# Attention with a fused feed-forward layer: three bursts of four key tiles in a batch's step instead of four bursts of three

## The chip, the cores and the metric

The kernel runs on one core of one Trainium2 chip. The time is that of the device in microseconds (us), from launch to the end of the program on this core. All times below are in us unless marked ns. Engines: TensorE (PE, with its weight loads as PEld), VectorE (DVE), ScalarE (ACT), GpSimd (POOL) and SyncE (SP), which only issues transfers here.

## What is computed

32 batches of 56 queries attend to 1500 keys each, in 16 heads of 8 columns, and a small feed-forward layer follows. Cut to what matters (the expert's gate is fixed, so one expert is left):

```python
def xattn(key, value, query):          # key = value = ctx, query = layernorm(x)
    k = split_heads(key @ Wk + bk)
    v = split_heads(value @ Wv + bv)
    q = split_heads(query @ Wq + bq)
    scores = einsum('bhqd,bhkd->bhqk', q, k) / sqrt(8)
    attn = softmax(scores, axis=-1)
    y = einsum('bhqk,bhkd->bhqd', attn, v)
    return merge_heads(y) @ Wo + bo
x = x + xattn(ctx, ctx, layernorm(x))   # x: 32 x 56 x 128, ctx: 32 x 1500 x 128
x = x + ffn(layernorm(x))               # 128 -> 256 -> 128, relu
```

## The kernel before

**Stages.** The 1500 keys of a batch are 12 tiles of 125 keys. A function `step(b)` is written once for each engine, and each engine runs it for b = -1 to 31 (steps 2 to 29 in a loop on the compute engines). In step b three batches are at work: batch b has its scores, exponents and products with V; batch b+1 gets its V and the maxima for its softmax; batch b+2 has its context transposed and projected to K. The sums of batch b-1 are inverted and its result is stored.

**Instructions on TensorE.** A *half score* (`score`, L498) is two matmuls of 224 columns for one key tile and half of the heads; there are 24 a step, alternating between two PSUM banks, so half score n waits until ScalarE has taken the exponent (`exponent`, L665) of half score n-2. A *maximum* (`score_max`, L467) scores 500 keys for two heads; VectorE reduces it (`reduce_max`, L843). There are 24 a step, rotating over three banks, so maximum n waits for reduction n-3. A *burst* (`attend`, L513) multiplies the exponents of `ST` key tiles with V in four column strips. The context passes in three *units* of 500 keys: `transpose_ctx` (L428) to `store_ctx_t` on ScalarE (L680); GpSimd splits it in a high and a low part (`split_ctx`, c_hi and c_lo, L317 and L320); `project_k` (L443 to L446) multiplies; ScalarE keeps the high part (`store_k_hi`, L688), VectorE the rest (`store_k_lo`, L861). `project_v` (L455) makes V of four tiles, and ScalarE copies it (`store_v`, L674).

**Banks that are shared.** Units 0, 1 and 2 of K go to banks B, A, B; the V products all go to bank A; the turned sums (`turn_sums`, L522) and the spread inverse (`spread_inverse`, L530) go to B. Hence these waits on TensorE: the V product of unit 0 for `k_lo` of unit 1, `turn_sums` for `k_lo` of unit 2.

**The order by hand.** A step is cut in `SLOTS` slots of `SU = 2 * ST` half scores, and a burst stands ahead of half score 2 of each slot: in the first slot the last tiles of batch b-1, then those scored one slot before. EARLY stands for the place ahead of half score 4 of a slot, LATE for the place behind its last. `T_AT`, `K_AT` and `V_AT` say at which place which units are transposed, projected to K and to V. `MX_COUNTS` has a row for each slot and a column for each entry of `MX_PLACES`: how many maxima are issued there. VectorE reduces in the same order; `K_LO_AT` says ahead of which reduction of a slot `k_lo` of which unit stands. In the last slot the sequence on TensorE ends in the shift of the softmax: VectorE's `split_shift` (L849 to L855) after reduction 23, `shift_rows` on TensorE (L474), three copies on VectorE (L883) and one on ScalarE (L710), for which half score 0 of the next step waits. ScalarE stores at the same places (`stores`). An engine works through its own list in order, so whatever stands behind a wait stands too.

**Ring.** The exponents of six tiles have room in `probs` (`RING`). `in_first` marks work that only the first step, b = -1, has at a place: queries of the first quarter on TensorE and ScalarE, and the root of the variance on ScalarE. `O_AT` puts the projection of finished attention rows in the last step.

**Transfers.** SyncE repacks K into `k_pack` in two parts; GpSimd opens a gate for each (L364) when `k_lo` is stored and enough of batch b has been scored. GpSimd issues the repacking of the queries (L356) behind the last split.

Of the kernel before, what the change touches and what calls it, by code (L numbers as in the profile page):

```python
# [42 lines left out]
def xattn_ffn_kernel(nc, x, ctx, Wk, bk, Wv, bv, Wq, bq, Wo, bo, W1, b1, W2, b2, out):  # L43
# [26 lines left out]
    assert KT * KP == SK and KP <= 128 and TT * 128 == TOK and NQ * QC == TOK and B % 2 == 0  # L70


    ST = 3
    SLOTS = KT // ST
    SU = 2 * ST
    LAST = SLOTS - 1
    RING = 2 * ST
    EARLY, LATE = 0, 1
    T_AT = {(0, EARLY): (0, 1), (0, LATE): (2,)}
    K_AT = {(1, EARLY): (0,), (1, LATE): (1,), (2, EARLY): (2,)}  # L80
    V_AT = {(2, LATE): (0,), (LAST, EARLY): (1,), (LAST, LATE): (2,)}


    MX_PLACES = (1, "sums", "attend", 2, 3, "early", 4, 5, "late")
    MX_COUNTS = ((0, 0, 0, 1, 1, 1, 1, 1, 1), (1, 0, 1, 1, 1, 0, 1, 1, 1), (1, 0, 1, 1, 1, 1, 1, 1, 0),
                 (1, 1, 1, 1, 0, 0, 0, 0, 0))
    MX_FIRST = [sum(sum(c) for c in MX_COUNTS[:s]) for s in range(SLOTS + 1)]
    assert MX_FIRST[-1] == MX
    K_LO_AT = {(1, 5): 0, (2, 0): 1, (2, 5): 2}
    O_AT = {0: 0, 1: 1, 2: 2}  # L90
    PARTS = ((0, 2), (2, UN))
    CTX_PARTS = ((0, 112), (112, KP))
# [2 lines left out]
    with ExitStack() as es:  # L95
# [104 lines left out]
        def inside(b, d=0):  # L200

            return not isinstance(b.n, int) or 0 <= b.n + d < B
# [166 lines left out]
        def _(pe):  # L369
# [32 lines left out]
            def project_rows(n, bank):  # L402

                lo, hi = TB[n]
                pe.wait_ge(attn_stored, -(-128 * hi // SQ))
                if n == 2:
                    pe.wait_ge(x1_stored, 1)
                for t in range(lo, hi):
                    last = mm(ps[:, bank, D * (t - lo):D * (t - lo) + D], attn_flat[:, 128 * t:128 * t + 128], wo_sb[:],
                              start=True, stop=True)  # L410
                last.then_inc(o_projected, 1)
# [122 lines left out]
            def step(b, in_first=lambda: None):  # L534
                bm, b1_, b2_ = b.plus(-1), b.plus(1), b.plus(2)

                def maxima(slot, place):
                    if inside(b, 1):
                        at = MX_PLACES.index(place)
                        first = MX_FIRST[slot] + sum(MX_COUNTS[slot][:at])  # L540
                        for n in range(first, first + MX_COUNTS[slot][at]):
                            score_max(b1_, n)

                def products(slot, when):
                    if inside(b, 2):
                        for u in T_AT.get((slot, when), ()):
                            transpose_ctx(b, b2_, u)
                        for u in K_AT.get((slot, when), ()):
                            project_k(b, b2_, u)
                    if inside(b, 1):  # L550
                        for u in V_AT.get((slot, when), ()):
                            project_v(b, b1_, u)

                for slot in range(SLOTS):
                    for n in range(SU):
                        if n == (2 if inside(b, 1) else 4):
                            maxima(slot, "sums")
                            if slot == LAST and inside(b, -1):
                                if inside(b, 2):
                                    pe.wait_ge(k_lo_stored, UN * (b2_.n + 1))  # L560
                                turn_sums(bm)
                            maxima(slot, "attend")

                            for t in range(ST):
                                if slot == 0 and inside(b, -1):
                                    attend(bm, KT - ST + t)
                                elif slot and inside(b):
                                    attend(b, ST * (slot - 1) + t)
                        if n == 4:
                            maxima(slot, "early")  # L570
                            products(slot, EARLY)
                            if slot in O_AT and inside(b) and not inside(b, 1):
                                project_rows(O_AT[slot], PROJ_BANK[O_AT[slot]])
                        if n in MX_PLACES:
                            maxima(slot, n)
                        if slot == LAST and n == 5 and inside(b, 1):
                            shift_rows(b1_)
                        if inside(b):
                            score(b, SU * slot + n)
                    if slot == LAST and inside(b, -1):  # L580
                        spread_inverse(bm)
                    products(slot, LATE)
                    maxima(slot, "late")
                    if slot == 1:
                        in_first()
# [37 lines left out]
            late = len(TB) - 1  # L623
# [16 lines left out]
        def _(act):  # L640
# [19 lines left out]
            def exponent(b, n):  # L660
                t, half = n // 2, n % 2
                act.wait_ge(scored, 2 * KT * b.n + n + 1)
                if inside(b, -1) or t >= RING:
                    act.wait_ge(av_done, KT * b.n + t - RING + 1)
                nc.scalar.activation(probs[0:KP, 2 * (t % RING) + half], ps[0:KP, score_banks(b)[n % len(score_banks(b))], 0:HALF], ACT.Exp,  # L665
                                     scale=SCALE).then_inc(exped, 1)
# [24 lines left out]
            def step(b, in_first=lambda slot: None):  # L691
                b1_, b2_ = b.plus(1), b.plus(2)
                def stores(slot, when):
                    if inside(b, 2):
                        for u in T_AT.get((slot, when), ()):
                            store_ctx_t(b, b2_, u)
                        for u in K_AT.get((slot, when), ()):
                            store_k_hi(b, b2_, u)
                    if inside(b, 1):
                        for u in V_AT.get((slot, when), ()):  # L700
                            store_v(b, b1_, u)

                for slot in range(SLOTS):
                    for n in range(SU):
                        if n == 4:
                            stores(slot, EARLY)
                        if slot == LAST and n == 4 and inside(b, 1):
                            act.wait_ge(shift_rowed, b1_.n + 1)
                            for c in SHIFT_PIECES[1]:
                                copy(*shift_copy(b1_, c)).then_inc(shift_stored[1], 1)  # L710
                        if inside(b):
                            exponent(b, SU * slot + n)
                    stores(slot, LATE)
                    in_first(slot)

            def before_queries(slot):
                if slot == 0:
# [33 lines left out]
            early = TB[-1][0]  # L751
# [206 lines left out]
```

## Time and profile before

| | |
|---|---|
| median of 3 runs (lowest to highest) | 827.49 us (827.2 to 828.79) |
| the profiled execution, its span | 831.67 us, 829.9 us |
| mean granted clock of TensorE in it | 0.988 of full speed |
| TensorE busy | 804.4 us, 97% |
| VectorE busy | 679.4 us, 82% |
| ScalarE busy | 549.1 us, 66% |
| GpSimd busy | 435.6 us, 52% |
| the largest group on TensorE: maxima (L467) | 323.6 us, 768 of them |
| P·V (L513) | 173.7 us, 6144 instructions |

A busy share is the union of an engine's records. Matmuls overlap in the records, and their ends are modelled; how long one holds TensorE is read from the distance of two starts. A timeline row merges equal instructions that follow each other and gives the first one's start and the time to the last one's end.

### The profile page before, as it was taken

The page shows a single profiled execution, that of the slowest core. Times are in us where ns is not written, and L with a number is a line of the kernel's source. Part 1 is how long each engine was busy: PE and PEld are TensorE (multiplying, and loading weights), DVE is VectorE, ACT ScalarE, POOL GpSimd, SP SyncE. Part 2 cuts the span into 40 slices and gives each one's busy share as a digit, 9 for nine tenths or more (in the row PEclk, how much of TensorE's full clock was granted, in tenths as well). Part 3 has the DMA queues.
Part 4 walks back from the last instruction along what each step waited for, and adds up shares of the span by engine and source line. Part 5 has one row for each costly group of instructions (what it writes and reads, how often), then busy time and mean ns, then how long its engine had stood idle before and what let it go on. Part 6 is the DMA issues. An engine that isn't in the chain of part 4 may idle for free.

```text
span 829.9 us, 29922 instructions
## 1 busy us (share of the span) xinstructions
PE 804.4 (97%) x10221; PEld 682.5 (82%) x10221; DVE 679.4 (82%) x1322; ACT 549.1 (66%) x1116; POOL 435.6 (52%) x692
## 2 busy tenths in 40 slices
PE   4789999999999999999999999999999999999997
PEld 2468888888888888888888888888888888888875
DVE  5678888888888888888888888888888888888865
ACT  3347666767676667767676767676767676766673
POOL 7755555654456566545565655455566544565000
PEclk9789999999999999999999999999999999999999
DMA  7565665556555655665665556656655565555201
GB/s 162 148 164 119 154 152 145 135 140 156 133 148 133 163 132 133 151 157 129 149 149 140 135 133 142 154 143 149 149 136 131 145 156 132 149 131 127 49 3 44
DMA packets 59487, 112.11 MB, mean 135 GB/s; under 512 B 20258, under 2 KB 43172, under 8 KB 59460
## 3 DMA queue, kind: packets, MB, share of 16 engines
q1 hardware_dynamic: 47172, 100.72, 50.1%
q0 software_dynamic: 12288, 11.03, 5.4%
q8 instruction: 16, 0.26, 0.2%
q14 instruction: 11, 0.09, 0.0%
HBM read 26.02 MB, written 0.92 MB: 32 GB/s over the span
## 4 chain that ended last, share of the span: by engine, by line
PE 95%; DVE 3%; DMA 1%; ACT 1%; issue 0%; SPq 0%; ACTq 0%
PE ps L467 25%; PE ps L498 21%; PE ps L513 20%; PE ps L455 10%; PE ps L428 5%; PE ps L443 3%; PE ps L444 3%; PE ps L446 2%; PE ps L474 1%; DVE mx L843 1%; PE ps L522 1%; PE ps L610 1%; PE ps L618 1%; DMA ctx_rows<-in_ctx_dram 1%; PE ps L530 1%; PE ps L385 1%
## 5 line engine op out<-in xcount | busy, mean ns | idle before, releaser
L843 DVE TENSOR_REDUCE mx<-ps 112x1 f32<-112x500 f32 x768 | 474.7, 670 | 42.3 <-PE ps L467 37.1
L665 ACT ACTIVATE probs<-ps 125x448 f32<-125x448 f32 x768 | 378.2, 551 | 198.1 <-PE ps L498 196.6
L467 PE MATMUL ps<-k_pack,q_mx 96*112 96x500 f32 x768 | 323.6, 424 | 2.7 <-DVE mx L843 1.9
L498 PEld LDWEIGHTS ps<-q_pack,k_pack 128*125 128x125 f32 x1536 | 262.1, 188 | 35.8 <-issue 6.2
L498 PE MATMUL ps<-q_pack,k_pack 128*125 128x224 f32 x1536 | 289.3, 278 | 1.6 <-DVE q_pack L883 0.4
L356 POOL DMA_DIRECT2D q_mx<-q_diag x384 | 189.7, 502 | 7.0 <-issue 6.3
L513 PE MATMUL ps<-probs,v_ext 125*32 125x112 f32 (+1 forms) x6144 | 173.7, 261 | 0.0
L467 PEld LDWEIGHTS ps<-k_pack,q_mx 96*112 96x112 f32 x768 | 136.0, 178 | 39.4 <-DVE mx L843 17.8
L513 PEld LDWEIGHTS ps<-probs,v_ext 125*32 125x32 f32 (+1 forms) x6144 | 141.3, 104 | 26.4 <-issue 15.0
L332 POOL CAST q_pack<-q_mx 96x896 fp32r<-96x896 f32 x32 | 29.7, 929 | 209.1 <-PE ps L498 203.7
L320 POOL TENSOR_TENSOR c_lo<-ctx_t,c_hi 128x500 fp32r<-128x500 f32 x93 | 117.0, 1258 | 17.1 <-POOL c_hi L317 16.9
L317 POOL CAST c_hi<-ctx_t 128x500 fp32r<-128x500 f32 x93 | 55.8, 600 | 94.8 <-ACT ctx_t L680 84.3
L455 PE MATMUL ps<-wv_sb,ctx_t 128*125 128x128 f32 x768 | 101.2, 275 | 0.0
L455 PEld LDWEIGHTS ps<-wv_sb,ctx_t 128*125 128x125 f32 x768 | 92.5, 189 | 0.3
L688 ACT ACTIVATE k_hi<-ps,bk_sb 128x500 fp32r<-128x500 f32 x96 | 65.5, 682 | 27.8 <-PE ps L446 26.3
L861 DVE SCALAR_TENSOR_TENSOR k_lo<-ps,bk_sb,k_hi 128x500 fp32r<-128x500 f32 x96 | 70.5, 734 | 15.4 <-ACT k_hi L688 13.5
L674 ACT COPY v_ext<-ps 125x512 f32<-125x512 f32 x96 | 56.3, 587 | 12.9 <-PE ps L455 11.4
L680 ACT COPY ctx_t<-ps 128x500 f32<-128x500 f32 x96 | 53.3, 588 | 15.0 <-PE ps L428 11.3
L428 PE MATMUL ps<-ident,ctx_rows 125*128 125x125 f32 x384 | 53.9, 278 | 4.7 <-DMA ctx_rows<-in_ctx_dram 4.7
L883 DVE CAST q_pack<-ps 32x224 fp32r<-32x224 f32 x96 | 37.1, 387 | 18.8 <-PE ps L474 16.7
L428 PEld LDWEIGHTS ps<-ident,ctx_rows 125*128 125x128 f32 x384 | 45.6, 145 | 8.3 <-issue 5.7
L822 DVE COPY acc_sb<-ps 128x224 f32<-128x224 f32 x32 | 12.5, 392 | 35.7 <-PE ps L513 35.7
(86 smaller groups left out, 472.6 us busy)
## 6 DMA issues: line engine op xcount, KB each, us to landing
k_pack<-k_hi SPq DMA_DIRECT2D x256, 125.0 KB, 2.4
ctx_rows<-in_ctx_dram SPq DMA_DIRECT2D x32, 672.0 KB
k_pack<-k_lo SPq DMA_DIRECT2D x128, 125.0 KB, 2.4
k_pack<-k_hi SPq DMA_DIRECT2D x256, 62.5 KB, 2.0
q_mx<-q_diag POOLq DMA_DIRECT2D x384, 28.0 KB, 1.7
k_pack<-k_lo SPq DMA_DIRECT2D x128, 62.5 KB, 2.0
ctx_rows<-in_ctx_dram SPq DMA_DIRECT2D x32, 78.0 KB
x_sb<-in_x_dram SPq DMA_DIRECT2D x1, 896.0 KB, 5.7
```

The lines of the kernel that those rows point to most:

```text
L320: nc.gpsimd.tensor_tensor(c_lo[:, cols], ctx_t[:, b2_.par, cols], c_hi[:, cols].bitcast(F32), ALU.subtract).then_inc(c_lo_made, 1)
L356: pool.dma_start(q_mx[R * term:R * term + R, b2_.par, g].bitcast(F32), q_diag[R * g:R * g + R, part].rearrange("p i q -> p (i q)").bitcast ...
L428: last = nc.tensor.transpose(ps[:, bank, KP * s:KP * s + KP], ctx_rows[:, b2_.par, UT * u + s], ident[0:KP, 0:KP])
L455: last = mm(ps[0:KP, V_UNIT[u], D * s:D * s + D], ctx_t[:, b1_.par, KP * t:KP * t + KP], wv_sb[:], start=True, stop=True)
L467: mm(ps[0:PC, X_BANK[n % len(X_BANK)], 0:UC], q_mx[:, b1_.par, p // 2, PC * (p % 2):PC * (p % 2) + PC], k_pack[0:3 * R, b1_.par, p // 2, U ...
L498: last = mm(ps[0:KP, banks[n % len(banks)], GC * g:GC * g + GC], k_pack[:, b.par, 2 * half + g, KP * t:KP * t + KP], q_pack[:, b.par, 2 * ...
L513: last = mm(ps[R * j:R * j + hi - lo, O_BANK, PC * i:PC * i + PC], v_ext[:, b.par, t, j, lo:hi], probs[0:KP, 2 * (t % RING) + j // 2, GC * ...
L665: nc.scalar.activation(probs[0:KP, 2 * (t % RING) + half], ps[0:KP, score_banks(b)[n % len(score_banks(b))], 0:HALF], ACT.Exp, scale=SCALE ...
L674: copy(dst, src).then_inc(v_stored, 1)
L688: nc.scalar.activation(k_hi[:, UC * u:UC * u + UC], ps[:, K_UNIT[u], 0:UC], ACT.Identity, bias=bk_sb[:]).then_inc(k_hi_stored, 1)
L843: vec.tensor_reduce(mx[:, n % PAIRS, n // PAIRS:n // PAIRS + 1], ps[0:PC, X_BANK[n % len(X_BANK)], 0:UC], AX.X, ALU.max).then_inc(max_redu ...
L861: vec.scalar_tensor_tensor(k_lo[:, cols], ps[:, K_UNIT[u], 0:UC], bk_sb[:], k_hi[:, cols].bitcast(F32), ALU.add, ALU.subtract).then_inc(k_ ...
```

## The change

`ST` becomes 4, so that a step has three slots of eight half scores, and a burst has four tiles. The ring stays at six tiles. A slot has a third place for products and stores, MIDDLE, ahead of its half score 6, and the tables are written anew: 9, 10 and 5 maxima in the three slots. The shift stands at half score 6 of the last slot, and on ScalarE the first step's root of the variance moves ahead of the LATE stores of slot 0. Of the tables the diff shows those of `k_lo` and of K.

```diff
-    ST = 3
+    ST = 4
...
-    RING = 2 * ST
-    EARLY, LATE = 0, 1
+    RING = 6
+    EARLY, MIDDLE, LATE = 0, 1, 2
...
-    K_AT = {(1, EARLY): (0,), (1, LATE): (1,), (2, EARLY): (2,)}
-    V_AT = {(2, LATE): (0,), (LAST, EARLY): (1,), (LAST, LATE): (2,)}
+    K_AT = {(0, LATE): (0,), (1, EARLY): (1,), (1, MIDDLE): (2,)}
+    V_AT = {(1, LATE): (0,), (LAST, EARLY): (1,), (LAST, LATE): (2,)}
...
-    K_LO_AT = {(1, 5): 0, (2, 0): 1, (2, 5): 2}
+    K_LO_AT = {(1, 2): 0, (1, 7): 1, (LAST, 0): 2}
...
+                        if n == 6:
+                            maxima(slot, "middle")
+                            products(slot, MIDDLE)
                         if n in MX_PLACES:
                             maxima(slot, n)
-                        if slot == LAST and n == 5 and inside(b, 1):
+                        if slot == LAST and n == 6 and inside(b, 1):
                             shift_rows(b1_)
...
-                        if slot == LAST and n == 4 and inside(b, 1):
+                        if n == 6:
+                            stores(slot, MIDDLE)
+                        if slot == LAST and n == 6 and inside(b, 1):
                             act.wait_ge(shift_rowed, b1_.n + 1)
...
+                    if slot == 0:
+                        in_first(slot)
                     stores(slot, LATE)
-                    in_first(slot)
+                    if slot:
+                        in_first(slot)
```

The order of the instructions is shown at three places, all of step 1, the last one ahead of the loop. In these rows `mx` is a reduction's result, `ps` is PSUM.

VectorE's whole list of that step up to the inverted sums (L827 before, L835 now), before:

```order
L822 COPY acc_sb<-ps 128x224
L843 TENSOR_REDUCE mx<-ps 112x1 x11
L861 SCALAR_TENSOR_TENSOR k_lo<-ps,bk_sb,k_hi 128x500
L843 TENSOR_REDUCE mx<-ps 112x1 x2
L861 SCALAR_TENSOR_TENSOR k_lo<-ps,bk_sb,k_hi 128x500
L843 TENSOR_REDUCE mx<-ps 112x1 x5
L861 SCALAR_TENSOR_TENSOR k_lo<-ps,bk_sb,k_hi 128x500
L843 TENSOR_REDUCE mx<-ps 112x1 x5
L827 RECIPROCAL inv_sum<-ps 112x8
```

and after the change:

```order
L830 COPY acc_sb<-ps 128x224
L851 TENSOR_REDUCE mx<-ps 112x1 x11
L869 SCALAR_TENSOR_TENSOR k_lo<-ps,bk_sb,k_hi 128x500
L851 TENSOR_REDUCE mx<-ps 112x1 x5
L869 SCALAR_TENSOR_TENSOR k_lo<-ps,bk_sb,k_hi 128x500
L851 TENSOR_REDUCE mx<-ps 112x1 x3
L869 SCALAR_TENSOR_TENSOR k_lo<-ps,bk_sb,k_hi 128x500
L851 TENSOR_REDUCE mx<-ps 112x1 x3
L835 RECIPROCAL inv_sum<-ps 112x8
```

`k_lo` of unit 2 stood behind 18 reductions and stands behind 19, with 3 instead of 5 between it and the inverted sums; `k_lo` of unit 1 moved from behind 13 to behind 16.

TensorE from the V product of unit 0 (L455) to `turn_sums` (L522) and the maximum behind it, before:

```order
L455 MATMUL ps<-wv_sb,ctx_t 125x128 x4
L498 MATMUL ps<-q_pack,k_pack 125x224 x2
L467 MATMUL ps<-k_pack,q_mx 112x500
L498 MATMUL ps<-q_pack,k_pack 125x224 x2
L467 MATMUL ps<-k_pack,q_mx 112x500
L522 MATMUL ps<-ident,acc_sb 112x128 x2
L467 MATMUL ps<-k_pack,q_mx 112x500
```

and after the change:

```order
L455 MATMUL ps<-wv_sb,ctx_t 125x128 x4
L467 MATMUL ps<-k_pack,q_mx 112x500
L498 MATMUL ps<-q_pack,k_pack 125x224 x2
L467 MATMUL ps<-k_pack,q_mx 112x500
L498 MATMUL ps<-q_pack,k_pack 125x224 x2
L467 MATMUL ps<-k_pack,q_mx 112x500
L522 MATMUL ps<-ident,acc_sb 112x128 x2
L467 MATMUL ps<-k_pack,q_mx 112x500
```

Three maxima (18, 19 and 20) now stand between the V product and the sums; before there were two (20 and 21).

TensorE at the end of the step, from the V product of unit 1 through the shift (L474) and the spread inverse (L530) to the last V product, before:

```order
L455 MATMUL ps<-wv_sb,ctx_t 125x128 x4
L498 MATMUL ps<-q_pack,k_pack 125x224 x2
L474 MATMUL ps<-ident_r,shift 128x112 x2
L498 MATMUL ps<-q_pack,k_pack 125x224 x2
L530 MATMUL ps<-ident,inv_mask 128x112 x2
L455 MATMUL ps<-wv_sb,ctx_t 125x128 x4
```

and after the change:

```order
L455 MATMUL ps<-wv_sb,ctx_t 125x128 x4
L498 MATMUL ps<-q_pack,k_pack 125x224 x4
L474 MATMUL ps<-ident_r,shift 128x112 x2
L498 MATMUL ps<-q_pack,k_pack 125x224 x4
L530 MATMUL ps<-ident,inv_mask 128x112 x2
L455 MATMUL ps<-wv_sb,ctx_t 125x128 x4
```

Two half scores stand on each side of the shift where there was one.

## Rows read from the trace of the kernel before

**Rows 1.** The page: busy time by engine, and TensorE's clock in 40 slices.

```profile
PE 804.4 (97%) x10221; PEld 682.5 (82%) x10221; DVE 679.4 (82%) x1322; ACT 549.1 (66%) x1116; POOL 435.6 (52%) x692
...
PEclk9789999999999999999999999999999999999999
```

**Rows 2.** Timeline of TensorE, a burst (start, us, engine, line, operation); windows opened inside it.

```profile
297.68 1.36 PE L513 MATMUL ps<-probs,v_ext 125*32 125x112 f32 x48
...
298.09 0.95 PE L513 MATMUL ps<-probs,v_ext 125*32 125x112 f32 x32
...
298.47 0.57 PE L513 MATMUL ps<-probs,v_ext 125*32 125x112 f32 x16
298.97 0.49 PE L467 MATMUL ps<-k_pack,q_mx 96*112 96x500 f32 x1
299.29 0.38 PE L498 MATMUL ps<-q_pack,k_pack 128*125 128x224 f32 x2
```

**Rows 3.** Timeline ahead of the third burst of the same step, TensorE and VectorE.

```profile
302.53 0.67 DVE L843 TENSOR_REDUCE mx<-ps 112x1 f32<-112x500 f32 x1
...
302.89 0.38 PE L498 MATMUL ps<-q_pack,k_pack 128*125 128x224 f32 x2
303.25 0.48 PE L467 MATMUL ps<-k_pack,q_mx 96*112 96x500 f32 x1
303.66 0.30 PE L513 MATMUL ps<-probs,v_ext 125*32 125x112 f32 x4
```

**Rows 4.** Timeline of TensorE ahead of the turned sums.

```profile
309.05 0.38 PE L498 MATMUL ps<-q_pack,k_pack 128*125 128x224 f32 x2
309.27 0.40 PE L467 MATMUL ps<-k_pack,q_mx 96*112 96x500 f32 x1
309.50 0.38 PE L522 MATMUL ps<-ident,acc_sb 128*112 128x128 f32 x2
```

**Rows 5.** Timeline of VectorE, reductions and k_lo.

```profile
299.49 1.26 DVE L843 TENSOR_REDUCE mx<-ps 112x1 f32<-112x500 f32 x2 [0.75 <-PE ps L467]
...
303.70 0.73 DVE L861 SCALAR_TENSOR_TENSOR k_lo<-ps,bk_sb,k_hi 128x500 fp32r<-128x500 f32 x1
304.35 3.01 DVE L843 TENSOR_REDUCE mx<-ps 112x1 f32<-112x500 f32 x5
```

**Rows 6.** Timeline of TensorE at the end of the step and the seam.

```profile
312.16 1.05 PE L455 MATMUL ps<-wv_sb,ctx_t 128*125 128x128 f32 x8
312.96 0.46 PE L498 MATMUL ps<-q_pack,k_pack 128*125 128x224 f32 x2
...
313.57 0.44 PE L498 MATMUL ps<-q_pack,k_pack 128*125 128x224 f32 x2
313.84 0.36 PE L530 MATMUL ps<-ident,inv_mask 112*128 112x112 f32 x2
314.04 1.05 PE L455 MATMUL ps<-wv_sb,ctx_t 128*125 128x128 f32 x8
315.12 0.58 PE L498 MATMUL ps<-q_pack,k_pack 128*125 128x224 f32 x3
```

**Rows 7.** Timeline of ScalarE, copies of V and exponents.

```profile
308.81 0.59 ACT L674 COPY v_ext<-ps 125x512 f32<-125x512 f32 x1 [0.22 <-PE ps L455]
309.29 0.99 ACT L665 ACTIVATE probs<-ps 125x448 f32<-125x448 f32 x2
...
313.25 0.59 ACT L674 COPY v_ext<-ps 125x512 f32<-125x512 f32 x1
```

**Rows 8.** Timeline of GpSimd, the low part of unit 0.

```profile
296.54 1.26 POOL L320 TENSOR_TENSOR c_lo<-ctx_t,c_hi 128x500 fp32r<-128x500 f32 x1 [0.19 <-POOL c_hi L317]
```

**Rows 9.** Timeline of the first step, VectorE and TensorE.

```profile
16.10 1.49 DVE L861 SCALAR_TENSOR_TENSOR k_lo<-ps,bk_sb,k_hi 128x500 fp32r<-128x500 f32 x2 [0.24 <-ACT k_hi L688]
...
18.21 1.00 PE L439 MATMUL ps<-ctx_t,wk_sb 128*128 128x500 f32 x2
```

**Rows 10.** Busy time of a stretch of the last step (length, each engine, clock, transfers).

```profile
802.30:804.17 1.87, 1.87 (x17) 1.39 (x20) 1.84 (x9) 1.73 (x5) 0.00 (x0) 1.00 0.00 0
```

More of the change, by code:

```diff
@@ L76, in xattn_ffn_kernel @@
     LAST = SLOTS - 1
-    RING = 2 * ST
-    EARLY, LATE = 0, 1
-    T_AT = {(0, EARLY): (0, 1), (0, LATE): (2,)}
-    K_AT = {(1, EARLY): (0,), (1, LATE): (1,), (2, EARLY): (2,)}
-    V_AT = {(2, LATE): (0,), (LAST, EARLY): (1,), (LAST, LATE): (2,)}
-    MX_PLACES = (1, "sums", "attend", 2, 3, "early", 4, 5, "late")
-    MX_COUNTS = ((0, 0, 0, 1, 1, 1, 1, 1, 1), (1, 0, 1, 1, 1, 0, 1, 1, 1), (1, 0, 1, 1, 1, 1, 1, 1, 0),
-                 (1, 1, 1, 1, 0, 0, 0, 0, 0))
+    RING = 6
+    EARLY, MIDDLE, LATE = 0, 1, 2
+    T_AT = {(0, EARLY): (0, 1), (0, MIDDLE): (2,)}
+    K_AT = {(0, LATE): (0,), (1, EARLY): (1,), (1, MIDDLE): (2,)}
+    V_AT = {(1, LATE): (0,), (LAST, EARLY): (1,), (LAST, LATE): (2,)}
+    MX_PLACES = (1, "sums", "attend", 2, 3, "early", 4, 5, "middle", 6, 7, "late")
+    MX_COUNTS = ((0, 0, 0, 1, 1, 1, 1, 1, 1, 1, 1, 1), (1, 0, 1, 1, 1, 1, 1, 1, 0, 1, 1, 1),
+                 (1, 1, 1, 1, 1, 0, 0, 0, 0, 0, 0, 0))
     MX_FIRST = [sum(sum(c) for c in MX_COUNTS[:s]) for s in range(SLOTS + 1)]
     assert MX_FIRST[-1] == MX
-    K_LO_AT = {(1, 5): 0, (2, 0): 1, (2, 5): 2}
+    K_LO_AT = {(1, 2): 0, (1, 7): 1, (LAST, 0): 2}
     O_AT = {0: 0, 1: 1, 2: 2}
```

## The prediction

> **What bounds the kernel now.** I read the busy shares first. TensorE works 97% of the span, and its clock stands at the full level from the third fortieth on [rows 1], so a step (one batch through the three pipelined stages) is as long as TensorE's list of matmuls plus the few places where it stands. What counts is therefore the distance from one TensorE start to the next, not the duration of a record, since matmuls overlap. In plain stretches a maximum takes 0.23 and the two matmuls of a half score 0.22 [rows 4]. Three places are dearer. A burst of P·V has edges; a TensorE instruction that waits for another engine pays the wait and then 0.09 more, because its weights are not loaded ahead (the waiting maximum lasts 0.48 instead of 0.40 [rows 3, 4]); and at the seam between steps the first score stands for the shift. I number the maxima 0 to 23 and the half scores 0 to 23 of a step.
>
> **What goes: one burst.** The burst in [rows 2] lasts 298.97 - 297.68 = 1.29 to the next start. Its second and third key tiles begin 0.38 apart, so three tiles take 1.14 and 0.15 is fixed. The maximum behind it takes 0.32 (299.29 - 298.97) instead of 0.23: 0.09. The twelve tiles stay, so four bursts becoming three removes one set of edges. Which set? The third burst before had a maximum ahead of it that stood for VectorE (score at 302.89, maximum at 303.25: 0.36 instead of 0.22, so 0.14) and a late entry (303.66 - 303.25 = 0.41 instead of 0.23, so 0.18) [rows 3]. With these it cost 0.14 + 0.18 + 0.15 + 0.09 = 0.56; without the wait and its consequence an edge is worth only about 0.33. Ahead of the new second burst three K matmuls give VectorE time to catch up, so I take 0.55, and 0.33 for the other end.
>
> **What is added at the place of the sums.** `turn_sums` writes the bank that K of unit 2 was projected into, so TensorE waits there for `k_lo` of that unit. Before, VectorE had done it long ahead. Now it stands in VectorE's list behind maximum 18, and maximum 18 is the "late" one, issued by TensorE only after the V product of unit 0. Count from TensorE's start of maximum 18. VectorE starts to reduce it 0.52 later (298.97 in [rows 2], 299.49 in [rows 5]); two reductions take 1.26 and one 0.67 [rows 3, 5], so the next operation starts 0.59 on; `k_lo` lasts 0.73 [rows 5]; TensorE starts 0.05 after that (the reduction from 302.53 for 0.67 ends at 303.20, the waiting maximum starts at 303.25 [rows 3]). That is 1.89. TensorE itself needs 0.32 + 0.22 + 0.23 + 0.22 + 0.23 = 1.22 for maximum 18, score 16, maximum 19, score 17 and maximum 20. It stands 0.67, and 0.09 for the unloaded weights: **0.76 a step**. Queued behind it are maximum 21 and the last burst, so everything moves.
>
> The rows show reductions starting 0.59 apart although each lasts 0.67, and `k_lo` starts 0.65 ahead of the next reduction [rows 5]. The Trainium skill, in "VectorE: DVE Perf Modes", section "The DRAIN you can't avoid", has the next VectorE operation start only when the pipe has emptied; by that the wait would be 0.08 longer and the total some 2.3 us higher, and the trace does not agree, so the measured distance stands.
>
> **What is added at the end of the step.** The V product of unit 1 now stands ahead of score 20 instead of score 22, and four scores follow it with only the shift between them. ScalarE copies V first and then takes exponents 20 and 21, and scores 22 and 23 need their banks. From the start of the V product: copy at 313.25 - 312.16 = 1.09 [rows 6, 7]; exponent 0.48 after the copy, two exponents 0.99 together [rows 7], so one lasts about 0.55 and they are 0.44 apart; hop 0.05 as above. Score 22 starts at 1.09 + 0.48 + 0.55 + 0.05 = 2.17, score 23 at 2.61. Then 0.27 + 0.09 to the spreading, 0.20 to the last V product, 0.80 to the next step's first score [rows 6]: 3.97. Before, the same stretch took 315.12 - 312.16 = 2.96 [rows 6]; two half scores (0.44) come into it from elsewhere, so it compares with 3.40: **+0.57 a step**. This already counts what is won: the first score stood 315.12 - 314.04 - 0.80 = 0.28 for the shift, and now the shift rows are done two scores earlier, so that wait is covered. The wait of the shift itself for maximum 23 is covered by the wait for exponent 20.
>
> **What costs nothing.** K of unit 0 now stands ahead of the second burst. TensorE has the same work up to there as before, so its three matmuls would start at about 297.59, 297.82 and 298.05, and the third needs `c_lo`, which GpSimd ends at 296.54 + 1.26 = 297.80 [rows 8]: 0.2 to spare. If that cover is gone it costs up to 0.1 a step. The transfers of k_pack and q_mx are issued by the same gates or earlier ones and are read a step later.
>
> **Outside the repeated steps.** At the start K of unit 2 is moved ahead of the first queries and must wait for `k_lo` of unit 0, which VectorE starts at 16.10 (two take 1.49); its two matmuls take about 0.9 (1.00 recorded) [rows 9], so queries begin some 1.8 late and all behind them too. The first full step saves a burst and has no sums: I take +1.3 for both. In the last step the third group of attention rows used to be added between bursts; now it comes after the last `store_attn` and VectorE's 1.87 for it (802.30 to 804.17, 1.84 busy [rows 10]) stand ahead of the last copy of the accumulator; less some slack, and with longer bursts for ScalarE, +2.0. Step 30, without `turn_sums`' wait: +0.3.
>
> **The sum.** Per step -0.55 + 0.76 + 0.57 = +0.78. Steps 1 to 29: 29 x 0.78 = 22.6. With 1.3 + 2.0 + 0.3 it is +26.2. The profiled execution took 831.67 (span 829.9): 857.9. The median of the runs shown is 827.49, 4.2 less: **853.7**. Ends of the unknown: per step 0.52 (none of the three 0.09 for unloaded weights) to 1.00 (a burst worth 0.33), and 1 to 6 outside: 843.6 to 862.5.
>
> **Rivals.**
> *VectorE late at the V product of unit 0.* It writes the bank of K unit 1 and waits for `k_lo` 1. From maximum 14 TensorE needs 2.49 to get there (four maxima and four scores at 0.23 and 0.22, three K matmuls of the same 500 columns at 0.23 each); VectorE, with reductions 14 and 15 and `k_lo`, 0.52 + 1.18 + 0.73 + 0.05 = 2.48. There is nothing to spare; with the lag of 0.14 that [rows 3] show and 0.09 for weights it is 0.23 x 29 = 6.7 more: 860.4. For it: `k_lo` 1 moves from behind 13 reductions to behind 16, while the V product moves ahead by two half scores.
> *One of the two waits is not there,* since some other delay has already covered it: without the sums' 0.76 about 831, without the end's (0.87 against the same list unhindered) about 828. Against: both follow from the order of one queue, with nothing between to hide them.
> *Faster: TensorE works on past a waiting instruction,* at the sums and at score 22. Then only the edges (0.55) and the old wait of the first score (0.28 and 0.03 at the shift) count: -0.86 x 29 + 3.6 = -21, 806. It decides where the new waits add up to under 0.74 a step. Against it: in [rows 3] the burst behind the waiting maximum starts only after it.
> *The clock falls.* The page's digits show a lower clock in the second and third fortieth, where TensorE stands often, and none after [rows 1]. Were a third of each step, 8 us of work, done at 1.2 instead of 2.4 GHz, it would take 8 x 29 = 232 more: some 1086. The Trainium skill, "TensorE: Matmul & The Clock Gate", section "A second HAM failure mode: psum-queue depth-cycling", tells of short idle times between groups of matmuls that make the clock swing; the waits of the kernel before have not done that in the steady part.
>
> **How the numbers follow.** Forecast 0.75, VectorE late 0.14, one wait missing 0.05 (0.03 of it no change), faster 0.03, clock 0.03. About 0.2% can be told from no change by this measurement. The range 844 to 864 takes in the forecast's own ends and the first rival. Faster 0.03, same 0.03, slower 0.94.
>
> **What would show it.** In the profile after: three bursts a step of about 1.67; at `turn_sums` TensorE stands about 0.7 for VectorE's `k_lo`, 29 times; scores 22 and 23 stand for ScalarE, none for the shift copies; and steps 0.78 longer from one shift to the next. It is wrong if `k_lo` of unit 2 ends ahead of maximum 20, if V's copy does not hold exponent 20, or if the removed edges are worth over 1.3 us.

## The result, and the profile after

| | before | after |
|---|---|---|
| median (lowest to highest) | 827.68 us (827.2 to 828.79), 4 runs | 855.0 us (854.71 to 856.7), 4 runs |
| ratio of after to before, with its 95% interval | | 1.0332 [1.0314, 1.035] |
| the profiled execution, its span | 831.67, 829.9 | 854.71, 853.0 |
| mean granted clock of TensorE in it | 0.988 | 0.990 |
| TensorE busy | 804.4, 97% | 800.5, 94% |

The changed kernel is 3.3% slower. TensorE is busy 4 us less in a span 23 us longer: that is the first thing to see in the page of the changed kernel, against [rows 1]. Its clock has the same digits after the first slices.

```profile
PE 800.5 (94%) x10221; PEld 680.2 (80%) x10221; DVE 676.5 (79%) x1322; ACT 552.7 (65%) x1116; POOL 434.7 (51%) x692
...
PEclk9889999999999999999999999999999999999999
```

The timeline of TensorE in the changed kernel at the three places that the prediction costs: a burst, the turned sums, the end of the step with the seam (start, us, engine, line, operation; in brackets the idle time ahead and who ended it).

```profile
305.50 1.74 PE L513 MATMUL ps<-probs,v_ext 125*32 125x112 f32 x64
307.17 0.48 PE L467 MATMUL ps<-k_pack,q_mx 96*112 96x500 f32 x1
307.49 0.38 PE L498 MATMUL ps<-q_pack,k_pack 128*125 128x224 f32 x2
...
312.33 0.47 PE L467 MATMUL ps<-k_pack,q_mx 96*112 96x500 f32 x1
...
313.29 0.39 PE L467 MATMUL ps<-k_pack,q_mx 96*112 96x500 f32 x1
314.29 0.42 PE L522 MATMUL ps<-ident,acc_sb 128*112 128x128 f32 x2 [0.60 <-DVE k_lo L869]
314.47 0.47 PE L467 MATMUL ps<-k_pack,q_mx 96*112 96x500 f32 x1
...
317.51 1.04 PE L455 MATMUL ps<-wv_sb,ctx_t 128*125 128x128 f32 x8
318.31 0.67 PE L498 MATMUL ps<-q_pack,k_pack 128*125 128x224 f32 x4
319.00 0.43 PE L474 MATMUL ps<-ident_r,shift 112*128 112x112 f32 x2
319.68 0.92 PE L498 MATMUL ps<-q_pack,k_pack 128*125 128x224 f32 x4 [0.24 <-ACT probs L668]
320.43 0.36 PE L530 MATMUL ps<-ident,inv_mask 112*128 112x112 f32 x2
320.62 1.05 PE L455 MATMUL ps<-wv_sb,ctx_t 128*125 128x128 f32 x8
321.43 0.67 PE L498 MATMUL ps<-q_pack,k_pack 128*125 128x224 f32 x4
322.03 1.72 PE L513 MATMUL ps<-probs,v_ext 125*32 125x112 f32 x61
```

Against [rows 2], a burst of four tiles takes 307.17 - 305.50 = 1.67 instead of 1.29 for three, and the maximum behind it 0.32 as before. Against [rows 4], the sums start 314.29 - 313.29 = 1.00 after the maximum ahead of them instead of 0.23. Against [rows 6], the stretch from the V product of unit 1 to the first score of the next step takes 321.43 - 317.51 = 3.92, with two half scores more, instead of 2.96; the first score follows 0.81 after the last V product instead of 1.08, so it no longer stands for the shift.

VectorE and ScalarE of the changed kernel at the last two of these places, as two timelines:

```profile
312.83 0.68 DVE L851 TENSOR_REDUCE mx<-ps 112x1 f32<-112x500 f32 x1 [0.28 <-PE ps L467]
313.43 0.73 DVE L869 SCALAR_TENSOR_TENSOR k_lo<-ps,bk_sb,k_hi 128x500 fp32r<-128x500 f32 x1
```

```profile
318.59 0.59 ACT L677 COPY v_ext<-ps 125x512 f32<-125x512 f32 x1 [0.27 <-PE ps L455]
319.07 0.99 ACT L668 ACTIVATE probs<-ps 125x448 f32<-125x448 f32 x2
```

Maximum 18 starts at 312.33, its reduction 0.50 later, `k_lo` 0.60 after that; the sums start 0.13 after the 314.16 at which `k_lo` ends. The waits of the changed kernel (engine, line, awaited engine: total, times, longest) have these two in every step; the second is that of the weight loads of a half score:

```profile
PE ps L522 <- DVE k_lo L869: 16.3, 29, 0.6
...
PEld ps L498 <- ACT probs L668: 12.3, 34, 0.4
```

**The step as a whole.** From one shift to the next a step takes 23.89 in the trace of before and 24.59 after (means of steps 2 to 29): +0.70. The profiled executions differ by 854.71 - 831.67 = 23.0: 28 x 0.70 = 19.6 in those steps, 0.3, 0.7 and 0.7 in steps 0, 1 and 30, 3.2 behind the last shift (41.5 instead of 38.3 to the end of TensorE's work), and -1.5 ahead of the first one.

### The profile page after: what moved, and what is told of

It is laid out like the page before. It is cut to its first block, busy times and chain, and to the rows that moved or that the text cites. A ratio compares the mean times of both kernels' runs of the same rounds, so it can differ in the third digit from the quotient of the medians.

```text
span 853.0 us, 29936 instructions
## 1 busy us (share of the span) xinstructions
PE 800.5 (94%) x10221; PEld 680.2 (80%) x10221; DVE 676.5 (79%) x1322; ACT 552.7 (65%) x1116; POOL 434.7 (51%) x692
## 4 chain that ended last, share of the span: by engine, by line
PE 86%; DVE 6%; issue 3%; ACT 3%; DMA 1%; SPq 0%; ACTq 0%; DVEq 0%
PE ps L467 20%; PE ps L498 19%; PE ps L513 19%; PE ps L455 10%; PE ps L428 5%; DVE k_lo L869 3%; PE ps L443 2%; PE ps L444 2%; PE ps L446 2%; DVE mx L851 2%; ACT probs L668 2%; PE ps L522 2%; PE ps L613 1%; DMA ctx_rows<-in_ctx_dram 1%; PE ps L621 1%
## 5 line engine op out<-in xcount | busy, mean ns | idle before, releaser
L851 DVE TENSOR_REDUCE mx<-ps 112x1 f32<-112x500 f32 x768 | 473.1, 672 | 50.2 <-PE ps L467 43.4
L467 PE MATMUL ps<-k_pack,q_mx 96*112 96x500 f32 x768 | 319.8, 418 | 2.6 <-DVE mx L851 1.4
L498 PEld LDWEIGHTS ps<-q_pack,k_pack 128*125 128x125 f32 x1536 | 266.8, 188 | 45.1 <-ACT probs L668 12.3
L513 PE MATMUL ps<-probs,v_ext 125*32 125x112 f32 (+1 forms) x6144 | 167.1, 261 | 0.0
L455 PE MATMUL ps<-wv_sb,ctx_t 128*125 128x128 f32 x768 | 102.2, 276 | 0.7 <-DVE k_lo L869 0.7
L455 PEld LDWEIGHTS ps<-wv_sb,ctx_t 128*125 128x125 f32 x768 | 92.2, 189 | 1.1 <-DVE k_lo L869 1.1
L830 DVE COPY acc_sb<-ps 128x224 f32<-128x224 f32 x32 | 12.5, 391 | 62.7 <-PE ps L513 62.7
L683 ACT COPY ctx_t<-ps 128x500 f32<-128x500 f32 x96 | 52.3, 578 | 14.2 <-PE ps L428 10.4
```

The costliest lines, as they stand in the source:

```text
L455: last = mm(ps[0:KP, V_UNIT[u], D * s:D * s + D], ctx_t[:, b1_.par, KP * t:KP * t + KP], wv_sb[:], start=True, stop=True)
L467: mm(ps[0:PC, X_BANK[n % len(X_BANK)], 0:UC], q_mx[:, b1_.par, p // 2, PC * (p % 2):PC * (p % 2) + PC], k_pack[0:3 * R, b1_.par, p // 2, U ...
L498: last = mm(ps[0:KP, banks[n % len(banks)], GC * g:GC * g + GC], k_pack[:, b.par, 2 * half + g, KP * t:KP * t + KP], q_pack[:, b.par, 2 * ...
L513: last = mm(ps[R * j:R * j + hi - lo, O_BANK, PC * i:PC * i + PC], v_ext[:, b.par, t, j, lo:hi], probs[0:KP, 2 * (t % RING) + j // 2, GC * ...
L851: vec.tensor_reduce(mx[:, n % PAIRS, n // PAIRS:n // PAIRS + 1], ps[0:PC, X_BANK[n % len(X_BANK)], 0:UC], AX.X, ALU.max).then_inc(max_redu ...
```

## The experiments

All medians stand beside runs of the kernel before on the same chip: 827.99 for the first four, 827.89 for the others, which were run on another chip. A *step* is always the mean distance of shifts in steps 2 to 29, and kernel 4 is that of experiment 4, and so on.

**1. Taking away the wait at the sums (e1_klo).** In the changed kernel, `k_lo` of unit 2 is done ahead of reduction 18 instead of behind it.

```diff
-    K_LO_AT = {(1, 2): 0, (1, 7): 1, (LAST, 0): 2}
+    K_LO_AT = {(1, 2): 0, (1, 7): 1, (1, 9): 2}
```

> The changed kernel with one entry of VectorE's table moved: k_lo of unit 2 stands ahead of reduction 18 instead of behind it. Theory (the wait of the turned sums is real time on TensorE's path): the wait of 0.69 to 0.76 a step goes, 29 times, less some 0.1 that maximum 21 may now wait, so 855.0 falls by 17 to 21, to 834 to 838, and the step to about 24.0. Rival (the wait only takes the place of a later one, at the shift or at the seam): 850 or more, with that later wait longer by as much.

Measured: 838.88 (838.28 to 840.22), 1.013 [1.0104, 1.0155] of before; 16.1 less than the changed kernel, just short of what was expected, and a step of 24.01. The timeline of its TensorE at the sums:

```profile
308.81 0.39 PE L467 MATMUL ps<-k_pack,q_mx 96*112 96x500 f32 x1
309.04 0.38 PE L522 MATMUL ps<-ident,acc_sb 128*112 128x128 f32 x2
309.35 0.48 PE L467 MATMUL ps<-k_pack,q_mx 96*112 96x500 f32 x1
```

The sums now follow the maximum after 0.23. But the maximum behind them comes 0.31 after the sums instead of 0.18 and is longer in its record (0.48): now it is this one that waits for VectorE. So 0.13 of what is won comes back as another wait (0.12 in the mean of the steps), and a step is 0.58 shorter. That the wait for `k_lo` is a cause, and some 16 us of the loss, is shown.

**2. Taking V's copy out of the way of the exponents (e2_copy).** On ScalarE alone, the copy of unit 1 moves behind exponent 21; TensorE's order stays.

```diff
+    V_COPY_AT = {(1, LATE): (0,), (LAST, MIDDLE): (1,), (LAST, LATE): (2,)}
...
-                        for u in V_AT.get((slot, when), ()):
+                        for u in V_COPY_AT.get((slot, when), ()):
                             store_v(b, b1_, u)
```

> The changed kernel with ScalarE's copy of V unit 1 moved behind exponents 20 and 21; TensorE's and VectorE's lists are untouched. Theory A (as predicted: the copy holds exponent 20, and that holds scores 22 and 23): most of the 0.57 a step at the end goes, 855 falls by 12 to 25, to 830 to 843. Theory B (four half scores in a row on two banks run at the pace of the way from score to exponent and back, whoever stands ahead of it): score 20 is only issued 0.8 behind the start of the V product, its exponent can end no earlier than about 0.4 + 0.05 + 0.55 later, so scores 22 and 23 still wait for all but about 0.1 to 0.25; 855 falls by 0 to 4, to 851 to 855.

Measured: 860.85 (860.15 to 861.96), 1.0397 [1.0371, 1.0422]: 6 slower than the changed kernel, with a step of 24.73. TensorE and then ScalarE at the end of a step:

```profile
318.92 1.04 PE L456 MATMUL ps<-wv_sb,ctx_t 128*125 128x128 f32 x8
319.72 0.67 PE L499 MATMUL ps<-q_pack,k_pack 128*125 128x224 f32 x4
320.41 0.43 PE L475 MATMUL ps<-ident_r,shift 112*128 112x112 f32 x2
320.89 0.92 PE L499 MATMUL ps<-q_pack,k_pack 128*125 128x224 f32 x4
...
321.84 1.10 PE L456 MATMUL ps<-wv_sb,ctx_t 128*125 128x128 f32 x8
322.73 0.92 PE L499 MATMUL ps<-q_pack,k_pack 128*125 128x224 f32 x4
323.57 1.17 PE L514 MATMUL ps<-probs,v_ext 125*32 125x112 f32 x40
```

```profile
320.29 0.98 ACT L669 ACTIVATE probs<-ps 125x448 f32<-125x448 f32 x2 [0.55 <-PE ps L499]
321.15 0.59 ACT L678 COPY v_ext<-ps 125x512 f32<-125x512 f32 x1
321.77 0.34 ACT L716 CAST q_pack<-ps 32x224 fp32r<-32x224 f32 x1
322.13 0.98 ACT L669 ACTIVATE probs<-ps 125x448 f32<-125x448 f32 x2
```

Exponent 20 now waits for its score alone, and score 22 still starts 1.17 after score 20 (320.89 - 319.72), where the changed kernel has 1.37 and the list without waits for exponents would need 0.96 (0.69 to the shift, 0.27 behind it, as experiment 3 shows). The copy was worth 0.20 of the 0.41 for which score 22 stood, no more. And the copy must go somewhere: it now holds exponents 22 and 23, which start 1.24 after score 22, and the next step's first two scores stand for them (0.89 from the last V product to the first, 0.84 for the two, instead of 0.81 and 0.60). 0.32 lost against 0.20 won makes 0.12 of the 0.14 by which a step is longer. The time lies outside both expected ranges, since neither theory asked where the copy would go. "V's copy holds exponent 20" falls as the cause of most of the loss.

**3. Other banks for the last two half scores (e3_banks).** TensorE's order and ScalarE's stay as in the changed kernel; half scores 22 and 23 go to two banks of the maxima's group and needn't wait for exponents 20 and 21.

```diff
+        def score_bank(b, n):
+            if inside(b, 1) and n >= 2 * KT - 2:
+                return X_BANK[n - 2 * KT + 3]
+            return score_banks(b)[n % len(score_banks(b))]
...
-                if inside(b, 1) and (inside(b, -1) or n >= 2):
+                if inside(b, 1) and n >= 2 * KT - 2:
+                    pass
+                elif inside(b, 1) and n < 2:
+                    if inside(b, -1):
+                        pe.wait_ge(exped, 2 * KT * b.n + n - 3)
+                elif inside(b, 1):
                     pe.wait_ge(exped, 2 * KT * b.n + n - 1)
```

> The changed kernel with half scores 22 and 23 of each step but the last in two of the banks of the maxima, which are free by then, so that they wait for no exponent; the sums' wait stays. Both theories on the end of the step: 0.5 to 0.6 a step goes, 30 steps, 855 falls by 15 to 18, to 837 to 840, and scores 22 and 23 follow the shift without a stand. Rival (the end of the step is bound by the shift's own chain over VectorE): within 4 of 855, with the first score of the next step standing for the shift copies instead.

Measured: 839.35 (836.86 to 840.33), 1.0125 [1.0095, 1.0155]: 15.7 less than the changed kernel, with a step of 23.99, 0.59 shorter. TensorE at the end of a step:

```profile
336.78 1.04 PE L460 MATMUL ps<-wv_sb,ctx_t 128*125 128x128 f32 x8
337.58 0.67 PE L508 MATMUL ps<-q_pack,k_pack 128*125 128x224 f32 x4
338.27 0.43 PE L479 MATMUL ps<-ident_r,shift 112*128 112x112 f32 x2
338.54 0.65 PE L508 MATMUL ps<-q_pack,k_pack 128*125 128x224 f32 x4
...
339.22 1.05 PE L460 MATMUL ps<-wv_sb,ctx_t 128*125 128x128 f32 x8
340.09 0.69 PE L508 MATMUL ps<-q_pack,k_pack 128*125 128x224 f32 x4
```

Score 22 follows the shift after 0.27 and the stretch takes 340.09 - 336.78 = 3.31 instead of 3.92. The copy is still ahead of exponent 20. So the stand came from four half scores in a row on two banks: the third needs the first's exponent, whether or not a copy stands ahead of that.

**4. Both (e4_klo_banks).** Experiments 1 and 3 in one kernel.

> Both edits, k_lo of unit 2 ahead of reduction 18 and half scores 22 and 23 in banks of the maxima. If both waits are on the path and independent, the gains add up: 855 less 17 to 21 less 15 to 18, 816 to 823, below the kernel before by 0.5 to 1.4%: the edges of the removed burst (0.55 a step, 16) less what start and end of the kernel lost. If one wait hides behind the other: 830 or more.

Measured: 821.73 (820.19 to 825.12), 0.9927 [0.9904, 0.995]: 33.3 less than the changed kernel, where 16.1 + 15.7 = 31.8 would be the plain sum. A step takes 23.41, 0.48 less than before. This is what three bursts give when neither new wait is there. Two smaller ones are left: from score 20 to score 22 it takes 0.96, of which 0.18 are a stand at the shift (kernel 6 takes 0.78), and 0.09 go at the maximum behind the sums (0.31 instead of the 0.22 of the kernel before).

**5. Cutting the bursts (e5_edges).** In kernel 4 each burst of four is cut in two of two with one maximum and one half score between them, so the edges of three bursts come back; the rest of the lists is unchanged.

```diff
+                def burst(slot, first, last):
+                    for t in range(first, last):
+                        if slot == 0 and inside(b, -1):
+                            attend(bm, KT - ST + t)
+                        elif slot and inside(b):
+                            attend(b, ST * (slot - 1) + t)
...
-                            for t in range(ST):
...
+                            burst(slot, 0, ST // 2)
+                        if n == (3 if inside(b, 1) else 4):
+                            burst(slot, ST // 2, ST)
```

> The kernel with both edits (k_lo of unit 2 ahead of reduction 18, half scores 22 and 23 in banks of the maxima), and each burst of four tiles cut in two of two tiles, ahead of half scores 2 and 3: six bursts a step, the same products. Theory (a burst has edges worth 0.27 to 0.33 whatever its length): three more edges a step are 0.8 to 1.0, 31 times, so 821.7 rises by 25 to 31, to 847 to 853. Rival (edges cost nothing, what the three bursts won was the old third burst's wait for VectorE): 820 to 826.

Measured: 847.59 (846.01 to 849.74), 1.0239 [1.022, 1.0258]; 25.9 more than kernel 4, and a step 0.845 longer, 0.28 for each burst. That is not the whole edge, since the stand at the shift shrinks at the same time: from score 20 to the shift it takes 0.55 instead of 0.69. With these 0.14 three more bursts cost 0.99, 0.33 for one that waits for nothing. The timeline of TensorE around one of the cuts:

```profile
344.97 0.97 PE L523 MATMUL ps<-probs,v_ext 125*32 125x112 f32 x32
345.87 0.48 PE L472 MATMUL ps<-k_pack,q_mx 96*112 96x500 f32 x1
346.19 0.38 PE L508 MATMUL ps<-q_pack,k_pack 128*125 128x224 f32 x2
346.50 0.97 PE L523 MATMUL ps<-probs,v_ext 125*32 125x112 f32 x32
347.40 0.48 PE L472 MATMUL ps<-k_pack,q_mx 96*112 96x500 f32 x1
```

Two tiles take 0.90 (345.87 - 344.97), four take 1.67 (305.50 to 307.17 above): 0.385 a tile and 0.13 fixed. The maximum behind adds 0.09 (0.32), and the score ahead of a burst takes 0.31 instead of 0.22: the three parts of an edge are 0.13, 0.09 and 0.09, 0.31 in this place.

**6. The tables in another order (e6_tables).** Kernel 4 with the maxima and `k_lo` spread so that less waits for VectorE, and the edit of experiment 7.

```diff
-    MX_COUNTS = ((0, 0, 0, 1, 1, 1, 1, 1, 1, 1, 1, 1), (1, 0, 1, 1, 1, 1, 1, 1, 0, 1, 1, 1),
-                 (1, 1, 1, 1, 1, 0, 0, 0, 0, 0, 0, 0))
+    MX_COUNTS = ((0, 0, 0, 2, 1, 1, 1, 1, 1, 1, 1, 1), (0, 2, 1, 1, 2, 0, 1, 0, 1, 1, 1, 0),
+                 (1, 2, 0, 1, 0, 0, 0, 0, 0, 0, 0, 0))
...
-    K_LO_AT = {(1, 2): 0, (1, 7): 1, (1, 9): 2}
+    K_LO_AT = {(1, 3): 0, (1, 7): 1, (1, 9): 2}
```

> The kernel with both edits, and three more: maxima 10, 10 and 4 by slot with other places, k_lo of units 0, 1 and 2 ahead of reductions 13, 17 and 19, and the last step's third group of attention rows added ahead of the last store_attn. With the last maximum of the step one place earlier the shift is ready before TensorE reaches it, so the stand of 0.1 to 0.2 there goes and that of maximum 21 shrinks: 0.2 a step, 6 us, and 1 to 2 at the end: 813 to 816, 1.5% below the kernel before. If VectorE cannot follow the denser maxima of the first two slots, waits of maxima appear there and it stays at 820 or more.

Measured: 816.39 (813.43 to 818.36), 0.985 [0.9827, 0.9873]. It is the fastest of all here, but its step is 23.37, only 0.045 below that of kernel 7, where 0.2 was expected. The stand at the shift did go: from score 20 to score 22 it takes 0.78 instead of 0.96. Most of that is lost again elsewhere in the step; the weight loads of the maxima, for one, now wait 14.3 us in all for VectorE instead of 9.9. So 28 x 0.045 = 1.3 of the 2.3 by which it beats kernel 7 lie in these steps, and the rest was not followed.

**7. The end of the program (e7_tail).** Kernel 4 with VectorE's third group of attention rows, in the last step, ahead of that step's `store_attn`.

```diff
-                    if slot == LAST and inside(b, -1):
-                        store_attn(bm)
                     if inside(b) and not inside(b, 1):
...
                             add_attention(O_AT[slot])
+                    if slot == LAST and inside(b, -1):
+                        store_attn(bm)
```

> The kernel with both edits, and in the last step alone VectorE adds the third group of attention rows ahead of the last store_attn instead of behind it. Theory (that work, 1.87, stood ahead of the last copy of the accumulator): from the last shift to the end of TensorE's work 1 to 2 less than the 41.6 of the kernel with both edits, so 820 to 821. Rival (other work is late there anyway): no difference in that distance.

Measured: 818.71 (817.52 to 819.87), 0.989 [0.9875, 0.9905]; 3.0 less than kernel 4, and 39.0 instead of 41.6 from the last shift to the end. In the changed kernel, VectorE works on the rows (L908) and the variance behind them ahead of the accumulator (L830), and TensorE's last sums (L522) and the layer behind them (L600) stand. Its VectorE, its TensorE, and TensorE of kernel 7 (lines 532 and 610 are the same two):

```profile
828.05 0.69 DVE L908 TENSOR_TENSOR x_sb<-ps,x_sb 128x512 f32<-128x512 f32 x1
...
829.84 0.36 DVE L830 COPY acc_sb<-ps 128x224 f32<-128x224 f32 x1
```

```profile
830.34 0.40 PE L522 MATMUL ps<-ident,acc_sb 128*112 128x128 f32 x2 [1.55 <-DVE acc_sb L830]
833.07 0.86 PE L600 MATMUL ps<-ident,probs 128*128 128x128 f32 x4 [2.32 <-DVE probs L793]
```

```profile
795.54 0.40 PE L532 MATMUL ps<-ident,acc_sb 128*112 128x128 f32 x2 [0.74 <-DVE acc_sb L840]
797.25 1.11 PE L610 MATMUL ps<-ident,probs 128*128 128x128 f32 x4 [1.30 <-DVE probs L803]
```

The sums' stand falls by 0.8, and the layer's by another 1.0 (in kernel 4 the two are 1.55 and 2.33, as in the changed kernel): the rows delayed what comes after the sums as well. The other 0.8 of the 2.6 is no shorter wait: the layer's next four matmuls (L623) take 2.85 in kernel 4, at a granted clock of 0.60, and 2.08 in kernel 7, at 0.83. Whether the edit changed the clock is not known.

**8. The wait at the sums in the kernel before (e8_late).** Four bursts of three as before; only `k_lo` of unit 2 is put late enough to be awaited.

```diff
-    K_LO_AT = {(1, 5): 0, (2, 0): 1, (2, 5): 2}
+    K_LO_AT = {(1, 5): 0, (2, 0): 1, (LAST, 1): 2}
```

> The kernel before with one entry moved: k_lo of unit 2 stands behind reduction 20 instead of behind reduction 17. Theory (the turned sums wait for a chain that starts at the last maximum ahead of k_lo): from maximum 20, VectorE starts 0.44 to 0.52 later, 0.59 to the next operation, 0.73 for k_lo, 0.05: 1.81 to 1.89, while TensorE needs 0.23 + 0.22 + 0.23 = 0.68, a stand of 1.13 to 1.21, less up to 0.1 that the shift stood before: 1.03 to 1.21 a step, 29 times, 30 to 35: 858 to 863. Rival (the stand is covered in part by the 0.28 for which the next step's first score stands anyway): 849 to 854.

Measured: 860.66 (858.31 to 861.57), 1.04 [1.0384, 1.0416]; a step of 24.99, 1.11 more than before. The timeline of its TensorE at the sums:

```profile
364.84 0.39 PE L467 MATMUL ps<-k_pack,q_mx 96*112 96x500 f32 x1
366.29 0.42 PE L522 MATMUL ps<-ident,acc_sb 128*112 128x128 f32 x2 [1.05 <-DVE k_lo L861]
366.47 0.47 PE L467 MATMUL ps<-k_pack,q_mx 96*112 96x500 f32 x1
```

Here the sums start 1.45 after the maximum ahead of them, 1.22 more than the 0.23 of [rows 4], and 1.17 more in the mean of the steps. The wait alone, without three bursts and without the new end of the step, costs nearly its length, 1.11 of 1.17 a step.

## Why the prediction was right, and where it was not

The time, 855.0, lies 1.3 from the forecast and inside its range. The terms, measured:

| us | predicted | measured | from |
|---|---|---|---|
| one burst's edges | -0.55 | -0.52 | what the other two leave of the step |
| wait at the sums | +0.76 | +0.69 | from the maximum ahead of the sums to the one behind, mean of the steps: 1.14 instead of 0.45 |
| end of the step and seam | +0.57 | +0.53 | 3.92 - 2.96 - 0.43 for two half scores |
| a step | +0.78 | +0.70 | shift to shift |
| steps 1 to 29 | 22.6 | 20.3 | 28 x 0.70 + 0.7 |
| the end, step 30 | +2.0, +0.3 | +3.2, +0.7 | trace of after |
| the start, with step 0 | +1.3 | -1.2 | the two profiled executions |
| profiled to profiled | +26.2 | +23.0 | |
| profiled execution to the median | -4.2 | +0.3 | |

*The burst.* Its size was right. In the table it is only what is left over, but the kernel before shows it directly: in the mean of its steps the third burst cost 0.09 ahead of the waiting maximum, 0.18 at the entry, 0.13 fixed and 0.09 behind it, 0.49. Experiment 4 fits as a sum: 0.49 for the burst and 0.21 for the first score's wait are won, 0.14 more at the shift and 0.09 at the maximum behind the sums are lost, which makes 0.47 of the 0.48. The bare edge, 0.31 to 0.33 in experiment 5, is the prediction's lower end of 0.33; the rest was the wait ahead of the third burst in [rows 3]. K of unit 0 cost nothing, as predicted: its three matmuls take 0.69 where they took 0.68.

*The sums.* The mechanism and its place were right: 29 waits, and experiments 1 and 8 take it away and put it in alone. From maximum 18 to the sums it was 1.89 by prediction and 1.96 in the step shown, 1.88 in every second one. The 0.09 for unloaded weights isn't paid there: the maximum behind the sums follows after 0.18, where it took 0.22 before. So it is 0.69 in the mean and not 0.76. The distances between VectorE's operations, 0.60 for a reduction of 0.68, are again shorter than the operations. The prediction weighed only half of what the Trainium skill says of this ("VectorE: DVE Perf Modes", section "The DRAIN you can't avoid"): the same paragraph adds that an operation that is not held starts earlier, and with this the trace agrees.

*The end of the step: the step that failed.* "ScalarE copies V first and then takes exponents 20 and 21, and scores 22 and 23 need their banks" gave +0.57, and each of its times came true (copy 1.08 after the V product, score 22 at 2.17). As a cause the copy is the smaller part. In the mean of the steps scores 22 and 23 stand 0.40 and 0.27 longer than in experiment 3, where neither waits for an exponent. Experiment 2 moves the copy away and wins 0.20 of these 0.67, and loses more behind it, since ScalarE's list at the seam has no room for it. Experiment 3 leaves the copy and gives other banks, and wins 0.59 a step. What the prediction missed is that four half scores in a row on two banks wait for the way from score to exponent to score even with nothing ahead of the exponent: 1.17 from score 20 to score 22. The chain was added up correctly for one order, but the prediction didn't ask which link would still hold if the first were gone.

*The first score* lost its wait for the shift copies, as predicted (0.81 instead of 1.08 behind the V product).

*The end of the program* was mis-sized, +3.2 instead of +2.0. The 1.87 of attention rows was put ahead of the accumulator's copy alone. The last sums do start 2.3 later, 21.87 instead of 19.57 after the last shift, but another 0.9 comes at the layer's first rows, which stand 2.32 for VectorE instead of 1.39. Experiment 7 moves the attention rows and wins 0.8 and 1.0 at these two places; the rest of the 3.2 was not followed. Why step 30 grew by 0.7 instead of 0.3 was not followed.

*The start and the median.* The queries' transposes are late as predicted (17.43 instead of 15.94), but the first shift came 1.5 earlier than in the profiled execution of before, not later. One pair of executions can't size this term: the first shift lies at 50.2 to 50.7 in four of the eight kernels with slots of eight half scores and at 52.0 to 52.3 in the other four. The profiled execution of before had a granted clock of 0.988 and was 4.2 above its median; of the 18 runs of before beside the experiments 17 had 0.994 to 0.998, and the one with 0.991 took 831.11. The four runs of the changed kernel had 0.988 to 0.992. So the prediction's deduction of 4.2 assumed that the changed kernel would get back in its other runs what the profiled execution of before had lost, and it didn't. The deduction put the forecast 4.5 too low and the terms put it 3.2 too high. That these nearly cancel is luck: the forecast was closer than its working. Whether the later queries are what keeps the clock lower in the first slices was not tried.

*The rivals.* VectorE late at the V product of unit 0: TensorE stands there for `k_lo` once in the whole trace (1.1, in the first step), not 29 times. One wait missing, or TensorE working past a wait: both waits are there in every step. The clock: its digits are full from the fourth slice on (9, 8, 8, 9; before they were 9, 7, 8, 9, so the prediction's "from the third" was one slice early), so the swing of which the Trainium skill tells ("TensorE: Matmul & The Clock Gate", section "A second HAM failure mode: psum-queue depth-cycling") is not what these short idle times bring in the steady part; with kernel 8's stand of 1.2 in every step the mean clock of its profiled run was 0.998.

## What to carry to other kernels

Fewer and larger groups save only their edges (here about 0.5 us a step for one burst, 0.33 of it without any wait), and a new order has to be checked at every shared bank: whose write frees it, how far back in that engine's list it now stands, and how many in a row use the same two banks. If a chain of waits explains a stand, take away each link in thought before naming a cause, since the next one may hold almost as long. A forecast made against one profiled execution should say what sets that execution apart from the median, and whether the changed kernel would share it.

## What the runs showed that was not expected

The stand at the sums is not the same in each step: it alternates between 1.00 and 0.92 from the maximum to the sums, with the parity of the step. The mean granted clock differs from run to run of one kernel, and the time with it by several us: kernel 6 took 813.43 and 813.59 at a mean of 0.998, 816.5 and 816.39 at 0.994, 818.36 at 0.987. In the profiled executions the lower clock shows in the first 60 us, and in most of them again near the end. One such stretch is from 17 to 35 us (length, TensorE, its weight loads, VectorE, ScalarE, GpSimd, granted clock, DMA share, GB/s), first the kernel before, then kernel 8, whose tables differ from it in one entry:

```profile
17.00:35.00 18.00, 13.03 (x40) 7.54 (x41) 10.03 (x22) 7.60 (x13) 10.42 (x20) 0.73 0.65 156
```

```profile
17.00:35.00 18.00, 12.32 (x51) 6.79 (x52) 13.35 (x28) 8.10 (x14) 11.83 (x22) 1.00 0.68 165
```

At 1.00 instead of 0.73, the window holds 51 of TensorE's matmuls instead of 40; the first shift of kernel 8 came at 46.65, that of before at 51.84. What decides the clock there was not tried.
